# Moving the softmax row sums of a tail walk to TensorE, the low parts of weights to GpSimd, and reordering each step

### What is the reference?

```python
# cross-attention (16 heads of 32), x is layer-normalized on its way in
scores = einsum('bhtd,bhsd->bhts', q, k) + bias
attn = einsum('bhts,bhsd->bhtd', softmax(scores), v)
x = x + attn.reshape(B, T, D) @ wo
# retention block on layernorm(x)
h = rmsnorm(x) * ln1
q, k, v = h @ Wq.T, h @ Wk.T, h @ Wv.T
g = sigmoid(h @ Wg.T)
y = retnet_scan(q, k, v, sigmoid(gamma))      # decayed causal attention, per head
y = group_norm(y) * g
x = x + y @ Wo.T
# ... then the gated MLP and the experts
```

### What does the change do?

- The exponentials of steps 116 to 127 (`SUM_FROM` on, the last chunk-groups of the last batch) are no longer added by GpSimd. TensorE multiplies each of them by ones straight from probT (`sum_strips`), gathering in the misc bank together with the totals that GpSimd had up to there; the separate `sum_up` of the last batch goes, and its four reciprocals become one.
- GpSimd makes the low parts of half of item 0, of items 2 and 3, and multiplies the decay matrix with the causal mask; VectorE keeps half of item 0 and item 1.
- In a step of the tail walk the job, the last group of scores and the turning of h stand behind the sums and the mixing. The high parts of items 0, 1 and 2 are made earlier in ScalarE's order; item 0's raw weights are loaded in four pieces, one into a part of `q`, and item 1 is loaded one step sooner.
- Behind the walk the order of jobs 17 to 24 and of VectorE's last gates, keeps and low parts differs, and the gated output has six banks in place of two.

```diff
--- before.py
+++ after.py
@@ -72,8 +72,9 @@
...
 TAIL_JOBS = 4 * G
-SPLIT_AT = {LAST_T - 1: [(0, c) for c in range(DC)]}
-SPLIT_AT |= {LAST_T + t0 + c // 2: [(i, c), (i, c + 1)] for i, t0 in ((1, 2), (2, 6), (3, 8)) for c in (0, 2)}
+SPLIT_AT = {LAST_T + t0 + c // 2: [(i, c), (i, c + 1)] for i, t0 in ((1, 1), (2, 5), (3, 8)) for c in (0, 2)}
+SUM_FROM = LAST * C * G + G
+OUT_BANKS = (4, 6, 0, 1, 2, 3, 4, 6)
@@ -115,6 +116,7 @@
...
+    u = min(u, SUM_FROM - 1)
     return ST * (u + 1) - sum(1 for w in range(u + 1) if w // G % C == 0)
@@ -241,7 +243,8 @@
...
-        item_raw = [x_res[:, 0:4], x_res[:, 0:4], x_res[:, 0:4], late, z[:, 0:4], z[:, 4:8], z[:, 4:8]]
+        item_raw = [None, x_res[:, 0:4], x_res[:, 0:4], late, z[:, 0:4], z[:, 4:8], z[:, 4:8]]
+        first_raw = [x_res[:, 0], x_res[:, 1], x_res[:, 2], q[:, 2].rearrange("p g t -> p (g t)")]
         item_w = [(w_hi[:, s], w_lo[:, s]) if s < 2 else (ctx_hi[:, 0], ctx_lo[:, 0]) for _, s in ITEMS]
@@ -249,7 +252,10 @@
...
         def out_bank(b):
-            return bank[4 + 2 * (b % 2)]
+            return bank[OUT_BANKS[b]]
+
+        def raw_of(i, c):
+            return item_raw[i][:, c, :] if i else first_raw[c]
@@ -335,6 +341,9 @@
...
                         sp.dma_start(rate_tmp[:, 0:H], env["gamma"].unsqueeze(0).broadcast_to([P, H])).then_inc(const_in, 16)
+                    if t == LAST_T:
+                        sp.wait_ge(item_lo, DC)
+                        load_item(1)
                     if a in ((5, 6) if b == 0 else (2, 3)) and b < B:
@@ -357,14 +366,16 @@
...
                         load_x(0, PARTS[0])
-                    if t in (TURN_STEP + 1, TURN_STEP + 3):
+                    if t == TURN_STEP:
+                        sp.wait_ge(st_mm, (LAST - 1) * C * H)
+                        sp.dma_start(first_raw[HALF - 1], env["Wk"].rearrange("(c p) n -> p c n", p=P)[:, HALF - 1]
+                                     ).then_inc(rk_in[1], 16)
+                    if TURN_STEP < t < TURN_STEP + HALF:
                         c = t - TURN_STEP - 1
-                        sp.wait_ge(turned, B + c + 2)
-                        sp.dma_start(x_res[:, c:c + 2], env["Wk"].rearrange("(c p) n -> p c n", p=P)[:, c:c + 2]
-                                     ).then_inc(rk_in[c // 2], 16)
+                        sp.wait_ge(turned, B + c + 1)
+                        sp.dma_start(first_raw[c], env["Wk"].rearrange("(c p) n -> p c n", p=P)[:, c]
+                                     ).then_inc(rk_in[c % 2], 16)
                     if t == LAST_T + 1:
-                        sp.wait_ge(item_lo, DC)
-                        load_item(1)
                         sp.wait_ge(ctx_lo_done, B * C * DC)
@@ -418,10 +429,10 @@
...
-                def item_low(i):
-                    for c in range(DC):
+                def item_low(i, c0=0):
+                    for c in range(c0, DC):
                         pool.wait_ge(item_hi, DC * i + c + 1)
-                        pool.tensor_tensor(item_w[i][1][:, c, :], item_raw[i][:, c, :], item_w[i][0][:, c, :].bitcast(F32),
+                        pool.tensor_tensor(item_w[i][1][:, c, :], raw_of(i, c), item_w[i][0][:, c, :].bitcast(F32),
                                            ALU.subtract).then_inc(item_lo, 1)
@@ -443,8 +454,17 @@
...
                         first_shift(i // (C * G) * G + i % (C * G))
-                    if 0 <= t - LAG < LAST_T:
+                    if 0 <= t - LAG < SUM_FROM:
                         add_up(t - LAG)
+                    if t == LAST_T - 1:
+                        pool.wait_ge(item_lo, 2)
+                        item_low(0, 2)
+                pool.wait_ge(item_lo, 2 * DC)
+                item_low(2)
+                item_low(3)
+                pool.wait_ge(decay_exp, 3)
+                pool.tensor_tensor(decay[:], decay[:], causal.unsqueeze(1).broadcast_to([P, H, T]), ALU.mult
+                                   ).then_inc(decay_step, 1)
                 item_low(4)
@@ -548,10 +568,11 @@
...
                     if i == 0:
-                        act.wait_ge(rk_in[c // 2], 32)
+                        act.wait_ge(rk_in[0], 48)
+                        act.wait_ge(rk_in[1], 48)
                     else:
                         act.wait_ge(item_in[ITEM_IN[i][0]], ITEM_IN[i][1])
-                    act.activation(item_w[i][0][:, c, :], item_raw[i][:, c, :], ACT.Copy).then_inc(item_hi, 1)
+                    act.activation(item_w[i][0][:, c, :], raw_of(i, c), ACT.Copy).then_inc(item_hi, 1)
@@ -605,17 +626,25 @@
...
                         high_part(n + 1, g)
+                    if t == LAST_T:
+                        keep_shift((B - 1) * G + G - 2)
                     if 0 <= t - LAG < LAST_T:
...
                         keep_job(t - LAST_T)
+                    if t == LAST_T - 1:
+                        item_high(0, 0)
+                        item_high(0, 1)
                     if t in TURN_AT:
...
                     i = t - SHIFT_STEP
-                    if i >= 0 and i % (C * G) < G and i // (C * G) < B:
+                    if i >= 0 and i % (C * G) < G and i // (C * G) < B and t != LAST_T:
                         keep_shift(i // (C * G) * G + i % (C * G))
+                    if t == LAST_T - 1:
+                        item_high(0, 2)
+                        item_high(0, 3)
                     if 0 <= t - Q_STEP < B:
@@ -633,24 +662,27 @@
...
                 keep_job(16)
+                for c in range(DC):
+                    item_high(4, c)
                 keep_job(17)
...
                 roots(2)
-                for c in range(DC):
-                    item_high(4, c)
                 keep_job(18)
...
                 high_h(LAST)
+                keep_job(19)
                 keep_y(2)
-                keep_job(19)
+                keep_job(20)
                 keep_y(3)
...
                     item_high(5, c)
+                keep_job(21)
+                keep_job(22)
                 act.activation(gT[0], gT[0], ACT.Sigmoid).then_inc(gate_done, 1)
-                for n in range(20, 24):
-                    keep_job(n)
+                keep_job(23)
+                keep_job(24)
                 norm_roots(0)
-                for n in range(24, 28):
+                for n in range(25, 28):
                     keep_job(n)
@@ -719,8 +751,7 @@
...
                         dve.wait_ge(wo_mm, b)
-                    src = misc[:, g * T:(g + 1) * T] if b < LAST else bank[g][:, 0:T]
-                    dve.reciprocal(aT[:, g, :], src).then_inc(rinv_done, 1)
+                    dve.reciprocal(aT[:, g, :], misc[:, g * T:(g + 1) * T]).then_inc(rinv_done, 1)
@@ -888,6 +919,9 @@
...
                         maxima(main_scores(t))
+                    if t == LAST_T - 1:
+                        item_low(0, 0)
+                        item_low(0, 1)
                     i = t - TOTAL_STEP
@@ -910,15 +944,19 @@
...
                             normal(b)
-                    for i, c in SPLIT_AT.get(t, ()):
-                        item_low(i, c)
+                    for i, c in SPLIT_AT.get(t - 1, ()):
+                        if i == 1:
+                            dve.wait_ge(item_lo, DC)
+                            item_low(i, c)
                     if 0 <= t - MOMENT_STEP2 < HALF - 1:
...
                         scales(1)
+                    if t == ROOT_STEP2 + 2:
                         dve.wait_ge(front, FRONT_SCALES[1])
-                    if 0 <= t - ROOT_STEP2 - 1 < HALF - 1:
-                        normal(HALF + t - ROOT_STEP2 - 1)
+                        dve.wait_ge(item_lo, 4 * DC)
+                    if 0 <= t - ROOT_STEP2 - 2 < HALF - 1:
+                        normal(HALF + t - ROOT_STEP2 - 2)
                     if t in (DECAY_STEP, DECAY_STEP + 1):
@@ -929,12 +967,9 @@
...
                             dc.then_inc(decay_step, 1)
-                    if t == DECAY_STEP + 3:
-                        dve.wait_ge(decay_exp, 3)
-                        dve.tensor_tensor(decay[:], decay[:], causal.unsqueeze(1).broadcast_to([P, H, T]), ALU.mult
-                                          ).then_inc(decay_step, 1)
-                for g in range(G):
-                    invert(LAST * G + g)
+                dve.wait_ge(total_mm, G * B)
+                dve.wait_ge(wo_mm, LAST)
+                dve.reciprocal(aT[:], misc[:].rearrange("p (g t) -> p g t", g=G)).then_inc(rinv_done, G)
                 divide(LAST)
@@ -947,9 +982,9 @@
...
                 normal(LAST)
+                low_h(LAST)
+                weigh(2)
                 pair_stats(0)
-                weigh(2)
-                low_h(LAST)
                 pair_stats(1)
@@ -970,15 +1005,15 @@
...
                 gate(4)
+                keep(1)
+                gate_lo(4)
                 gate(5)
-                gate_lo(4)
-                keep(1)
+                keep(2)
+                gate_lo(5)
                 gate(6)
-                gate_lo(5)
```

(74 more changed lines are left out.)

### Where does the old version spend its time?

One profiled execution on the slowest core, in us unless ns is written; L12 is line 12 of the kernel. 1 busy time (PEld: TensorE's weight loads), 2 busy tenths in 40 slices (PEclk: granted clock), 3 DMA queues, 4 the chain that ended last, 5 costly groups with the idle time before them and its releaser, 6 DMA issues. The chain is left out here.

```text
span 1946.7 us, 40378 instructions
## 1 busy us (share of the span) xinstructions
PE 1872.8 (96%) x16872; PEld 1430.1 (73%) x16872; DVE 1129.4 (58%) x2135; ACT 812.7 (42%) x1350; POOL 941.9 (48%) x735
## 2 busy tenths in 40 slices
PE   7999999999999999999999999878979999899998
PEld 6777777677677677677677676656757788799997
DVE  4436557556556656656656667576564353555555
ACT  3234434344344344344334344344434241366654
POOL 2116677677678677668677666566620000100003
PEclk9999999999999999999999999889989999899999
DMA  6122122121121121112212220311022202799994
GB/s 213 55 89 75 34 77 72 39 77 62 49 82 61 50 77 51 60 56 72 65 50 66 66 72 23 107 35 45 23 85 89 97 1 91 272 409 369 364 364 150
DMA packets 110230, 204.12 MB, mean 105 GB/s; under 512 B 9792, under 2 KB 47472, under 8 KB 104944
## 3 DMA queue, kind: packets, MB, share of 16 engines
q1 hardware_dynamic: 108784, 197.53, 29.3%
q0 software_dynamic: 1280, 4.20, 0.6%
HBM read 187.52 MB, written 14.18 MB: 104 GB/s over the span
## 5 line engine op out<-in xcount | busy, mean ns | idle before, releaser
L419 POOL TENSOR_TENSOR arena<-arena,probT 128x512 f32<-128x512 f32 x448 | 579.8, 1294 | 258.3 <-ACT probT L498 230.0
L710 DVE TENSOR_REDUCE negm<-bank 128x1 f32<-128x512 f32 x512 | 327.0, 686 | 179.6 <-PE bank L1037 175.2
L691 DVE TENSOR_TENSOR probT<-bank,arena 128x512 f32<-128x512 f32 (+1 forms) x512 | 291.5, 616 | 201.7 <-PE bank L1049 200.4
L498 ACT ACTIVATE probT<-probT 128x1024 f32<-128x1024 f32 x256 | 271.0, 1059 | 257.5 <-DVE probT L691 244.7
L492 ACT ACTIVATE arena<-bank 128x512 f32<-128x512 f32 x128 | 76.4, 597 | 464.0 <-PE bank L1010 464.0
L395 POOL TENSOR_TENSOR h_lo<-ctx_raw,h_hi 128x512 fp32r<-128x512 f32 x124 | 160.6, 1295 | 172.7 <-ACT h_hi L475 168.2
L1067 PEld LDWEIGHTS bank<-probT,arena 128*32 128x32 f32 x4096 | 104.1, 109 | 91.3 <-ACT probT L498 85.7
L1049 PEld LDWEIGHTS bank<-q,k 32*128 32x128 f32 x4096 | 126.8, 187 | 54.7 <-issue 44.1
L1010 PE MATMUL bank<-h_hi,w_hi 128*128 128x512 f32 x512 | 152.7, 420 | 11.4 <-ACT h_hi L475 11.4
L1049 PE MATMUL bank<-q,k 32*128 32x128 f32 x4096 | 151.1, 284 | 8.7 <-DVE probT L691 8.0
L1010 PE MATMUL bank<-w_hi,h_hi 128*128 128x512 f32 x512 | 152.3, 419 | 0.0
(11 more groups left out here) (269 smaller groups left out, 2870.6 us busy)
## 6 DMA issues: line engine op xcount, KB each, us to landing
arena<-w SPq DMA_DIRECT2D x10, 4096.0 KB, 14.7
w_sb<-w SPq DMA_DIRECT2D x40, 1024.0 KB, 7.7
x_res<-bias_table SPq DMA_DIRECT2D x64, 512.0 KB, 4.9
ctx_raw<-ctxT SPq DMA_DIRECT2D x124, 256.0 KB, 3.1
slots<-arena SPq DMA_DIRECT2D x17, 256.0 KB, 3.0
arena<-down SPq DMA_DIRECT2D x11, 256.0 KB, 2.6
b_sb<-b SPq DMA_DIRECT2D x10, 256.0 KB, 6.7
arena<-slots SPq DMA_DIRECT2D x10, 256.0 KB, 5.9
```

Source lines behind the costliest of these rows:

```text
L419: pool.tensor_tensor(total[:, g], total[:, g], part, ALU.add).then_inc(add_step, 1)
L498: act.activation(pT[:, u % 2, j:j + 2], pT[:, u % 2, j:j + 2], ACT.Exp).then_inc(exp_done, 1)
L691: dve.tensor_tensor(pT[:, u % 2, j, i0:], sc[:, i0:], shift[:, g, j].unsqueeze(1).broadcast_to([P, ST - i0, T]), ALU.add).then_inc(shifted, 1)
L710: dve.tensor_reduce(negm[:, c, h:h + 1], sc[:], AX.X, ALU.max, negate=True).then_inc(max_done, 1)
```

### What were the times without the change?

| | before |
|---|---|
| device time, median of 3 | 1944.57 us (1943.42 to 1947.36) |
| the profiled execution's own time | 1948.82 us |
| its span in the profile | 1946.7 us |
| TensorE matmul busy | 1872.8 us (96%) |
| TensorE weight load busy | 1430.1 us (73%) |
| VectorE busy | 1129.4 us (58%) |
| GpSimd busy | 941.9 us (48%) |
| ScalarE busy | 812.7 us (42%) |
| mean granted TensorE clock | 0.984 |

### What was predicted before the run?

TensorE, nearly full before the tail walk, there loses 27.3 us idle and about 11 us at half speed, at most about 38 us winnable. Sum: 1944.6 - 30 + 12 - 3, about 1923 us, range 1911 to 1936.

### Faster or slower?

Run time went down by 1.1%.

The kernel after took 1923.78 us (median of 4 runs, 1923.55 to 1925.81) against 1945.96 us for the kernel before on the same chip (median of 4 runs, 1943.42 to 1948.65; three of them are those of the table ahead of the prediction): ratio 0.9888, 95% interval 0.9871 to 0.9905. A second session gave 1923.58 us and 0.9875 (0.9857 to 0.9893). The prediction was 1923 us, 1911 to 1936.

A forecast was written before the change was run, and what follows sets the result against it.

The forecast's parts named there:

- 30 us back from gaps and the half clock: Tail walk: of at most about 38 us of TensorE idle time and half-speed running, about 30 us were expected back.
- the half clock: Tail walk: after each gap TensorE runs at half speed for a while, estimated at 11 us in all.
- 12 us for strips: Tail walk: twelve sets of strips added on TensorE's path, each 1.08 us, overlapped to about 1.0, so 12 us.
- 3 us behind the walk: Behind the walk, 7.5 us idle: more output banks, one reciprocal and a shorter chain to the last output give 2 to 4 us.
- VectorE was late because it made all low parts: Tail walk: VectorE makes all low parts at 1.32 us each while GpSimd adds for 82 us; ten of sixteen move to GpSimd.
- strongest argument for the other side: Tail walk: waits come from load, high part, low part behind a shared buffer, or turn up later; 1955 us; slower 0.09.
- 2 us more: Tail walk: placing strips and mixing ahead of a job gives low parts some 2 us more.

### Why was the prediction right, and which of its steps was not?

The forecast of 1923 us was met, 1923.78 us (ratio 0.9888, 0.9871 to 0.9905). The main cause of the gain is that TensorE no longer stands still in the tail walk: between the turned scores of step 128 and the first decayed mixing its idle time fell from 27.33 to 4.05 us and the walk from 140.93 to 116.95 us, while all stages outside it together moved by 1.5 us. About half of these 24.0 us came with earlier loads and high parts in a new order, with all sums and low parts where they had been (12.5 us), the rest with the move of the sums to TensorE (6.4 us net) and of half of one item's low parts to GpSimd (5.1 us). An item is one weight matrix of the jobs: item 0 is Wk, 1 Wq, 2 Wv, 3 Wg.

That the number fits to a microsecond is in part luck. The sum forecast 21 us of gain, and the spans of the two profiled executions differ by 25.5 us; the medians differ by 22.2 us because the profiled execution of before was 2.9 us above its median.

**The terms of the sum.** Forecast were 30 us back from gaps and the half clock, 12 us for strips, 3 us behind the walk. In the traces: 23.3 us of gaps. A step with strips takes 5.97 us and one without 5.10, so twelve sets cost 10.4 us; the totals in front of four of them add 0.2 each, and the former sums of the last batch (1.3 us) are gone: 10.0 us. The walk shortened by 24.0 us, so 24.0 + 10.0 - 23.3 = 10.7 us is left for the half clock, by subtraction. Read off the stretched instructions, the half clock cost 11.3 us before (forecast: 11) and 1.4 us after, so some 10 of the 10.7 us are it; in the 5.4 us behind the wait of 3.91 us the granted clock was 0.50. Both figures are estimates, from the same rows at full clock. Behind the walk it was 2.3 us. Gain and price were each off by some 2 to 4 us: 34 us back in place of 30, 10 in place of 12.

**Whose fault the gaps were.** The prediction said that VectorE was late because it made all low parts, with GpSimd busy adding, and counted their move to GpSimd as a source of the gain. For item 1 this was wrong. The prediction's strongest argument for the other side, that the waits came from the chain of load, high part and low part, named the cause. In the kernel before, VectorE itself stood waiting in front of item 1's low parts (VectorE's timeline, then the DMA queue's):

```profile
1242.28 3.24 DVE L772 TENSOR_TENSOR w_lo<-x_res,w_hi 128x512 fp32r<-128x512 f32 x2 [4.26 <-ACT w_hi L554]
```

```profile
1221.16 12.24 SPq L298 DMA_DIRECT2D x_res<-bias_table  x2
1233.45 0.51 SPq L302 DMA_DIRECT2D x_res<-Wq  x1
```

The load of item 1 stood behind bias loads that wait for the walk, although its buffer was free at the end of item 0's low parts, 15 us before. In the kernel after it goes ahead of them:

```profile
1218.20 0.38 SPq L308 DMA_DIRECT2D x_res<-Wq  x1
1219.07 10.81 SPq L304 DMA_DIRECT2D x_res<-bias_table  x2
```

The load is not the whole chain. For the first pair of item 1's high parts ScalarE waited 2.02 us for it; the second pair, whose low parts TensorE then waited for, came 8.0 us later at its own place in ScalarE's order, with no wait for a load. Item 2's load was issued at 1256.21, and its last high parts came at 1278.07. The second row below stands behind the longest gap, 5.23 us: VectorE waited for high parts of item 3, needed 3.46 us for two low parts beside the additions, and only then scaled the decay and subtracted the maxima, for which TensorE waited. VectorE's timeline of the kernel before, items 2 and 3:

```profile
1278.73 2.52 DVE L772 TENSOR_TENSOR w_lo<-x_res,w_hi 128x512 fp32r<-128x512 f32 x2 [2.13 <-ACT w_hi L554]
...
1297.70 3.46 DVE L772 TENSOR_TENSOR w_lo<-arena,w_hi 128x512 fp32r<-128x512 f32 x2 [3.93 <-ACT w_hi L554]
```

With all low parts given back to VectorE, each one step behind its high part, and everything else as after, the walk from step 129 on took 106.97 us against 106.98, and no job waited. The other side's outcome (the gaps stay, 1955 us) didn't come about, because the change repairs that very chain. GpSimd is a cover for item 2 all the same: with the late start and the old order put back, but item 2's low parts on GpSimd and the sums on TensorE, its first job waited 1.16 us where the kernel before waited 3.98.

**What each part is worth.** Four steps from before to after, by their walks of 140.93, 128.40, 122.01 and 116.95 us in one execution each (two executions of the kernel after differ by 1.3 us). (1) Early loads and high parts with the new order, sums and low parts still where they were: 12.5 us, of which 12.0 us from step 129 on (126.29 to 114.28). (2) The strips on TensorE, with the causal mask on GpSimd and one reciprocal: 6.4 us net of the strips' own cost (7.3 us less from step 129 on, 0.9 us more in step 128); these three were only moved together. The medians of one session agree, 1936.19 to 1928.93 us. (3) Half of item 0's low parts on GpSimd: 5.1 us, all in the first step (15.04 to 9.97 us), since four of them in front of VectorE's reciprocal held up TensorE's spreading of the maxima for 3.43 us. Here the prediction's argument, VectorE's share of low parts, was right; the trace shows it, while the ratios of the timed runs (0.9884 and 0.9888) are too coarse for it. (4) Moving items 2 and 3, once the starts are early: nothing that shows.

**The order.** The prediction counted on the strips and the mixing ahead of a job to give the low parts 2 us more. They give less: with item 1 loaded and split a step later, its first job waited 2.50 us in the new order (here only the mixing stands ahead of it, as the strips begin a step later) and 4.05 us in the old one, with the half clock behind it; item 2's, behind strips and mixing, waited 0.60 instead of 1.16 us. That is 1.6 and 0.6 us and a half clock avoided. With the early starts no job of items 1 to 3 waits in either order. With the old order and the rest as after the kernel took 1921.13 us in another session (ratio 0.9851, its interval overlapping that of the kernel after), and its walk was 114.37 us against 116.95 and 115.68 for two executions of the kernel after: the new order sends the last scores behind the job, and TensorE then waits 2.05 us for their maxima instead of 0.82. Undoing order and early start together cost 8.0 us on one chip (1931.60 against 1923.58).

**The strips.** The prediction took them as a price of 12 us paid for moving low parts. They pay differently. With the additions left on GpSimd (and mask, reciprocals and low parts on VectorE) GpSimd needed 5.8 us a step against TensorE's 5.10, and VectorE's instructions that read only SBUF, the on-chip buffer, slowed beside it: eight scalings of the decay took 5.74 us instead of 1.64, and TensorE waited 4.39 us for what stood behind them. The Trainium skill, page "SBUF — State Buffer", section "SBUF: two separate sides", says that a GpSimd instruction and a VectorE instruction in a two-port mode, or one with two SBUF inputs if GpSimd's reads SBUF too, lock the same pair of ports against each other, the later one being blocked. The traces agree: two low parts (two such inputs) took 2.56 to 3.22 us beside the additions and 1.28 us without, while the four subtractions that read one operand from a bank took 2.48 us in both. Whether the scalings, which have one SBUF tensor input, run in such a mode no run here shows. So of the mean of 1.32 us that the prediction took for a low part on VectorE, half was the price of the additions; alone a low part took 0.64 us.

**Open.** How much of the 1.59 us between gated output and MLP is due to the six output banks, and how the 7.3 us divide among strips, mask and reciprocal, was not tried; nor were early start and new order put into the kernel before one at a time, with the sums on GpSimd. All experiments keep the other order of jobs behind the walk.

### What carries over to other kernels?

When an engine waits for another one, look whether that other one was itself waiting: a gap put down to VectorE began with a load issued behind unrelated, waiting loads and with high parts a step late in ScalarE's order. Starting both a step earlier was worth 8.3 us where nothing else covered for it, and moving arithmetic off VectorE 5.1 us for the first item and nothing that shows for two later ones. Price work on GpSimd also by what it does to VectorE's two-operand instructions beside it; here the full engine was the cheaper home, at 0.87 us a step. Two covers for one latency don't add up: measure each undone alone and both together before keeping the one that costs something.

### What was not expected of the hardware?

- VectorE's tensor-by-scalar scalings of a 128x128 f32 tile, which have a single tensor input, suffered most beside GpSimd's additions: 0.20 us each alone (1.64 / 8) and 0.72 us beside them (5.74 / 8), a factor of 3.5, against 2.0 to 2.5 for the two-input low parts.
- Two executions of the same kernel with the same waits differed by 1.3 us in the walk: behind the wait of 2.05 us the spreading of the maxima took 1.08 us in one (granted clock 0.50) and 0.62 us in the other (1.00). So the half clock followed a gap of this length in one execution and not in the other. The waits of 3.5 us and more in front of jobs were followed by it in each trace of the walk that has them, the waits of 2.5 us were not, and one of 1.69 us in the kernel before was (at 1340.27, with another 1.21 us of idle time in front of the mixing ahead of it).
